# Tap pack behind the first bands, all tap products between pairs 2 and 3, hooks and last units re-placed

### What is the reference?

```python
x3 = _dwconv(x, w3, b3, 1)      # x here is _gn(input)
x5 = _dwconv(x, w5, b5, 2)
x7 = _dwconv(x, w7, b7, 3)
x_out = einsum('bchw,oc->bohw', concat([x3, x5, x7]), w_pw) + b_pw
g = mean(x_out, axis=(2, 3))
h = _mish(g @ w_a1.T + b_a1)
weights = softmax(h @ w_a2.T + b_a2)
out = input + einsum('bk,bkchw->bchw', weights, stack([x3, x5, x7]))
```

### What does the change do?

- The four quarters of the first row block go two to each of two DMA queues (SyncE 0 and 2, ScalarE 1 and 3), where it was three and one.
- The tap pack (`pack_t`) is asked for by SyncE behind the first bands, where ScalarE asked for it. ScalarE spreads it (`lane_taps`) after its three first `place` copies, where it did so before them.
- The tap products run at (2, 0), five of them, and at (3, 2), three, in one bank (7), where three ran before pair 0, two in it and three in pair 2.
- Transposes of groups 1 and 2 stand earlier or later by one to four matmuls, the statistics of set 3 and the gate's steps later by two to five, the list of ScalarE follows.
- Pairs 24 to 31 are mixed as units of 2, 2, 1, 1, 1, 1, where it was 4, 2, 1, 1. GpSimd adds the bias of four of these once unit 4 is mixed.

```diff
--- before.py
+++ after.py
@@ -60,7 +60,7 @@
 BAND_RING = 3
 
 EVICTED = 16
-UNITS = [(0, 4), (4, 4), (8, 4), (12, 4), (16, 4), (20, 4), (24, 4), (28, 2), (30, 1), (31, 1)]
+UNITS = [(0, 4), (4, 4), (8, 4), (12, 4), (16, 4), (20, 4), (24, 2), (26, 2), (28, 1), (29, 1), (30, 1), (31, 1)]
 EVICTED_UNITS = 4
 
 UNWEIGHED = 3
@@ -81,7 +81,7 @@
 CONV_BANKS = 4
 TURN_BANKS = (4, 5)
 FIRST_TURN_BANKS = (4, 5, 0, 1, 2)
-REACH_BANKS = (3, 7)
+REACH_BANKS = (7, 7)
 REACH_PARTS = (slice(0, 5), slice(5, 8))
 STAT_BANK, GATE_BANK = 6, 7
 
@@ -398,9 +398,9 @@
                 sp.dma_start(x_own[:, first:last, :], t["x_tiles"][:, first:last, :]).then_inc(x_in[n], 16)
 
             load_piece(sp, 0)
-            load_piece(sp, 1)
-            load_piece(sp, 3)
+            load_piece(sp, 2)
             load_bands(0)
+            sp.dma_start(packs["pack_t"][0:TAP_ROWS, :], t["pack_t"][0:TAP_ROWS, :]).then_inc(taps_in, 16)
             load_rows(1)
             load_rows(2)
             load_bands(1)
@@ -432,7 +432,8 @@
 
         @block.scalar
         def _(act):
-            load_piece(nc.scalar, 2)
+            load_piece(nc.scalar, 1)
+            load_piece(nc.scalar, 3)
             act.wait_ge(ones_set, 1)
             nc.scalar.activation(warm[:, :], ones[0:1, 0:1], ACT.Exp)
 
@@ -529,40 +530,37 @@
                 last.then_inc(x_biased[u], 1)
 
             zero_bands(1, 0)
-
-            act.wait_ge(piece_in[0], 16)
-            nc.scalar.dma_start(packs["pack_t"][0:TAP_ROWS, :], t["pack_t"][0:TAP_ROWS, :]).then_inc(taps_in, 16)
             zero_bands(1, 1)
+            place(0, 0)
+            place(0, 2)
+            place(0, 4)
             act.wait_ge(taps_in, 16)
             nc.scalar.copy(lane_taps[:, :, :].rearrange("t r (b c) -> t r b c", c=RC),
                            w_taps.rearrange("t (r c) -> t r c", c=RC).unsqueeze(2)
                            .broadcast_to((TAP_ROWS, NR, BC, RC))).then_inc(taps_spread, 1)
-            place(0, 0)
-            place(0, 2)
-            place(0, 4)
-            reach_part(0)
             act.wait_ge(scale_spread, 1)
             nc.scalar.copy(strip_scale[:, :], ps[:, GATE_BANK, 480:480 + RC]).then_inc(scale_copied, 1)
             evict(0)
             evict(1)
+            reach_part(0)
+            evict(2)
             reach_part(1)
-            evict(2)
-            corners(0)
             evict(3)
+            place(1, 0)
             evict(4)
-            place(1, 0)
             row_sums(0)
+            place(1, 2)
             evict(5)
             row_means()
-            place(1, 2)
+            corners(0)
+            evict(6)
+            place(1, 4)
             row_squares(0)
-            evict(6)
+            evict(7)
             row_variances()
-            place(1, 4)
-            evict(7)
             corners(1)
+            evict(8)
             place(2, 0)
-            evict(8)
             place(2, 1)
             evict(9)
             place(2, 2)
@@ -572,29 +570,29 @@
                                  bias=b_a1[:, 0:1]).then_inc(hid_copied, 1)
             evict(10)
             place(2, 4)
+            evict(11)
             act.wait_ge(gate_dve, GATE_CLAMPED)
             nc.scalar.activation(gate[:, 2, :], gate[:, 1, :], ACT.Exp).then_inc(gate_act, 1)
-            evict(11)
             evict(12)
+            evict(13)
+            place(3, 0)
             act.wait_ge(gate_dve, GATE_MAX)
             nc.scalar.activation(sm[:, 0:3], ps[:, GATE_BANK, 128:131], ACT.Exp, bias=sm[:, 4:5],
                                  accum_out=sm[:, 5:6]).then_inc(gate_act, 1)
-            evict(13)
-            place(3, 0)
             place(3, 1)
+            evict(14)
             place(3, 2)
             act.wait_ge(gate_dve, GATE_WEIGHTS)
             weigh(0)
             place(3, 3)
+            evict(15)
             place(3, 4)
-            evict(14)
-            evict(15)
             weigh(1)
             add_bias(4)
             weigh(2)
             add_bias(5)
-            add_bias(8)
-            add_bias(9)
+            add_bias(10)
+            add_bias(11)
 
         @block.gpsimd
         def _(pool):
@@ -716,8 +714,10 @@
             middle(1)
             scales(3)
             add_bias(UNWEIGHED)
-            add_bias(6)
-            add_bias(7)
+
+            pool.wait_ge(mixed, 1)
+            for u in range(6, 10):
+                add_bias(u)
 
         @block.vector
         def _(dve):
@@ -1046,8 +1046,9 @@
 
                 at = REACH_PARTS[part]
                 pe.wait_ge(taps_spread, 1)
-                if REACH_BANKS[part] == GATE_BANK:
-                    pe.wait_ge(scale_copied, 1)
+                pe.wait_ge(scale_copied, 1)
+                if part:
+                    pe.wait_ge(reach_copied, part)
                 for r in rs:
                     out = ps[:, REACH_BANKS[part], (r - at.start) * FW:(r - at.start + 1) * FW]
                     last = nc.tensor.matmul(out, lane_taps[:, r, :], tap_sel[:, :], start=True, stop=True)
@@ -1100,61 +1101,61 @@
             def between(pair, n):
 
                 at = (pair, n)
-                if at == (0, 0):
-                    reaches(0, (3, 4))
                 if at == (1, 1):
                     spread_scale()
                 if at == (2, 0):
+                    reaches(0, (0, 1, 2, 3, 4))
+                if at == (3, 2):
+                    reaches(1, (5, 6, 7))
+                if at == (2, 1):
                     group_means(1)
-                if at == (2, 1):
-                    reaches(1, (5, 6, 7))
-                if at == (2, 3):
+                if at == (3, 0):
                     group_vars(1)
+                if at == (4, 2):
+                    turn(1, 0)
                 if at == (5, 0):
-                    turn(1, 0)
+                    turn(1, 1)
                 if at == (5, 1):
                     group_means(2)
                 if at == (5, 2):
-                    turn(1, 1)
+                    turn(1, 2)
                 if at == (6, 0):
                     group_vars(2)
                 if at == (6, 1):
-                    turn(1, 2)
+                    turn(1, 3)
                 if at == (6, 3):
-                    turn(1, 3)
-                if at == (7, 1):
                     turn(1, 4)
                 if at == (9, 0):
                     turn(2, 0)
                 if at == (9, 2):
-                    group_means(3)
-                if at == (9, 3):
                     turn(2, 1)
                 if at == (10, 0):
-                    group_vars(3)
+                    group_means(3)
                 if at == (10, 1):
                     turn(2, 2)
                 if at == (10, 2):
+                    group_vars(3)
+                if at == (10, 3):
                     hidden_weights()
-                if at == (10, 3):
+                if at == (11, 0):
                     turn(2, 3)
-                if at == (11, 0):
+                if at == (11, 2):
+                    turn(2, 4)
+                if at == (12, 1):
                     gather_means()
-                if at == (11, 1):
-                    turn(2, 4)
-                if at == (11, 2):
+                if at == (12, 3):
                     hidden()
-                if at == (13, 0):
-                    logits()
                 if at == (13, 2):
                     turn(3, 0)
                 if at == (14, 0):
+                    logits()
+                if at == (14, 1):
                     turn(3, 1)
-                if at == (14, 2):
+                if at == (14, 3):
                     turn(3, 2)
-                if at == (15, 0):
+                if at == (15, 1):
                     turn(3, 3)
-                if at == (15, 2):
+                if at == (15, 3):
                     turn(3, 4)
 
             def bank_free(pair):
@@ -1165,8 +1166,6 @@
                     group = pair // PAIRS_IN_GROUP
                     for side in range(2):
                         pe.wait_ge(placed[side], items_until(turn_item(group, NG - 1), side))
-                if pair == REACH_BANKS[0]:
-                    pe.wait_ge(reach_copied, 1)
                 if CONV_BANKS <= pair < EVICTED + CONV_BANKS:
                     pe.wait_ge(evicted, pair - CONV_BANKS + 1)
                 if pair >= EVICTED and conv_bank(pair) in TURN_BANKS:
@@ -1217,7 +1216,6 @@
             for g in range(NG):
                 turn(0, g)
             group_vars(0)
-            reaches(0, (0, 1, 2))
             for pair in range(PAIRS):
                 convolve(pair)
```

### What did one profiled run look like?

How to read it: one execution, slowest core, us unless ns; L and a number is a source line. 1 busy time by engine, 2 the same in 40 slices (tenths; PEclk the granted TensorE clock), 3 DMA queues, 4 the chain that set the end, 5 groups by cost and what they waited for, 6 DMA issues and landing times.

```text
span 69.0 us, 1336 instructions; the slowest of 8 cores (67.2 to 69.0 us)
## 1 busy us (share of the span) xinstructions
PE 64.0 (93%) x420; PEld 61.8 (90%) x420; DVE 48.2 (70%) x120; ACT 40.2 (58%) x111; POOL 27.6 (40%) x60
## 2 busy tenths in 40 slices
PE   3999999999999998999889999999999999999910
PEld 3998999999999996999679899999999999999900
DVE  3986643936395979986946189989967739177970
ACT  2991364355879799267515337999999993000000
POOL 6791563950698499999300009920000000000000
PEclk9999999999999999999999999999999999999998
DMA  0779789999999999999920660018418798300431
GB/s 0 241 136 240 166 266 345 266 305 326 371 293 315 343 311 342 356 293 339 338 114 5 166 191 0 0 47 233 87 42 202 214 324 327 129 31 0 152 114 38
DMA packets 5110, 13.80 MB, mean 200 GB/s; under 512 B 912, under 2 KB 1904, under 8 KB 4848
## 3 DMA queue, kind: packets, MB, share of 16 engines
q1 hardware_dynamic: 4848, 13.52, 64.0%
q10 hardware_dynamic: 256, 0.21, 1.0%
HBM read 11.63 MB, written 2.10 MB: 199 GB/s over the span
## 4 chain that ended last, share of the span: by engine, by line
PE 72%; POOL 11%; DVE 9%; issue 4%; POOLq 0%; DVEq 0%
PE ps L1197 48%; PE ps L1070 10%; PE ps L1206 8%; DVE x_own L951 5%; POOL strips L650 3%; PE ps L1053 3%; POOL strips L660 2%; POOL prod L688 2%; POOL strips L646 1%; PE ps L1013 1%; DVE xT L366 1%; POOL scale L633 1%; POOL feats L668 1%; DVE bn L727 1%; DVE prod L816 1%
## 5 line engine op out<-in xcount | busy, mean ns | idle before, releaser
L1197 PE MATMUL ps<-bands,xT 128*128 128x192 f32 x256 | 47.6, 330 | 0.3 <-ACT xT L366 0.3
L1197 PEld LDWEIGHTS ps<-bands,xT 128*128 128x128 f32 x256 | 40.9, 189 | 0.7 <-ACT xT L366 0.6
L951 DVE SCALAR_TENSOR_TENSOR x_own<-ps,wt,x_own 128x512 f32<-128x512 f32 (+2 forms) x18 | 10.2, 572 | 4.7 <-ACT x_own L528 2.2
L1070 PE MATMUL ps<-ident,xn 128*128 128x128 f32 x72 | 12.1, 303 | 0.0
L366 ACT COPY xT<-ps 128x512 f32<-128x512 f32 (+1 forms) x15 | 8.0, 550 | 5.8 <-PE ps L1070 5.8
L1070 PEld LDWEIGHTS ps<-ident,xn 128*128 128x128 f32 x72 | 10.3, 159 | 0.4
L951 DVE SCALAR_TENSOR_TENSOR x_own<-y_own,wt,x_own 128x512 f32<-128x512 f32 x9 | 8.3, 935 | 0.2
L514 ACT ACTIVATE mix<-y_own,bmix,wt 128x64 f32<-128x64 f32 x24 | 8.3, 437 | 0.0
L727 DVE BATCH_NORM_STATS2 bn<-rows 128x6 f32<-128x512 f32 x12 | 7.7, 677 | 0.0
L701 POOL TENSOR_TENSOR x_own<-x_own,bmix 128x512 f32<-128x512 f32 (+1 forms) x3 | 3.9, 1321 | 8.0 <-DVE bmix L942 8.0
L1206 PE MATMUL ps<-ones_sb 128*128 128x128 f32 x24 | 6.0, 439 | 1.0 <-POOL ones_sb L601 1.0
(11 more groups left out here) (92 smaller groups left out, 52.8 us busy)
## 6 DMA issues: line engine op xcount, KB each, us to landing
rows<-x_rows_dram SPq DMA_DIRECT2D x7, 512.0 KB, 9.8
bands<-bands_dram SPq DMA_DIRECT2D x16, 168.0 KB, 4.5
bands<-bands_dram SPq DMA_DIRECT2D x16, 132.0 KB, 4.6
x_own<-x_tiles_dram SPq DMA_DIRECT2D x2, 1024.0 KB, 9.9
out_dram<-x_own SPq DMA_DIRECT2D x7, 256.0 KB, 4.1
rows<-x_rows_dram SPq DMA_DIRECT2D x3, 128.0 KB, 2.7
pack_g_sb<-pack_g_dram SPq DMA_DIRECT2D x1, 333.5 KB, 12.3
rows<-x_rows_dram ACTq DMA_DIRECT2D x1, 128.0 KB, 2.8
```

The source lines that it names most:

```text
L951: return nc.vector.scalar_tensor_tensor(own, branch(u, k), wt[:, k:k + 1], own, ALU.mult, ALU.add)
L1070: last = nc.tensor.matmul(ps[:, bank, n * P:(n + 1) * P], xn[:, group, at:at + WIN], ident[:, :], start=True, stop=True, is_transpose=True)
L1197: ins = nc.tensor.matmul(out[:, half, :, :, :], xT[:, c, 2 * BC * role:2 * BC * role + P], rhs, start=(role == 0), stop=(role == 1))
```

### How long did it take before?

| | us |
|---|---|
| median of 3 runs | 70.93 (70.92 to 75.2) |
| the profiled execution's own time | 70.72 |
| its span, slowest core (all: 67.2 to 69.0) | 69.0 |
| PE busy | 64.0 (93%) |
| DVE busy | 48.2 (70%) |
| ACT busy | 40.2 (58%) |
| POOL busy | 27.6 (40%) |
| granted TensorE clock, means of the cores | 0.992 to 1.000 |

### Faster or slower?

Run time went down by 2.7%.

The changed kernel is faster: ratio 0.9733 of the kernel before, 95% interval 0.968 to 0.9787, which is 69.0 us where before took 70.93. Repeated on another occasion the ratio was 0.9756 (0.9722 to 0.979), 68.90 us median against 70.69. The ratio and the two times are those of the executions near each kernel's fastest: besides the two at 69.0 the changed kernel had 70.40 and 70.08 us, and before had 75.2 and 73.74 besides 70.92 and 70.93.

The account below looks back on a forecast made before the run. The prediction took TensorE to bound the kernel, busy 64.0 of 69.0 us. Its terms, start -0.2, pair 0 +0.4, middle -0.7 and tail -0.1, summed to -0.6, giving 70.3 us, range 69.6 to 71.1.

Parts of the forecast that it names:

- TensorE bounds the kernel: Whole kernel: TensorE is busy 64.0 of 69.0 us, so only its idle time, its start and the tail can move.
- Start, -0.2: First row loads: two quarters on each queue land the last quarter earlier, where VectorE idled 0.25 us; -0.2 us.
- Pair 0 and the tap products, +0.4: Ahead of pair 0: without three tap products it starts about 0.3 us earlier, but some 0.7 returns later; +0.4 us.
- The two waits in the middle, -0.7: TensorE's idle 0.29 us ahead of pair 8 and 0.43 us ahead of the channel means both go; -0.7 us together.
- The gate's weights 0.9 us later, absorbed by VectorE: Gate: weights, made at 40.03, come about 0.9 us later; VectorE's 1.01 us idle before the first PSUM unit absorbs most.
- Tail, -0.1: After pair 31, TensorE's last work, three VectorE steps follow; mixing single units saves about 0.1 us.
- The way to the other side: At pair 24: a first unit mixed 2 us later makes TensorE wait about 1.1 us; 71.6 us, still short of 2%.

Follow-up runs that it names:

- the later hooks alone: Kernel before with only the placement of transposes, statistics and gate steps from pair 4 on, and ScalarE's list, as in the changed kernel: 69.88 us, ratio 0.9886.

### Why the prediction came out right in direction and mostly wrong in size

The forecast was 70.3 us (69.6 to 71.1), 0.6 below before, within 2% with a chance of 0.83. Measured were 69.0 us and a ratio of 0.9733 (0.968 to 0.9787), 1.9 us, below the range and in the class that was given 0.13. **The main cause of the measured outcome: with the four first loads shared two and two between the DMA queues, cores that go on at TensorE's low rate until 10 us became rare, from 106 of 416 core executions to 4 of 80.** The time is that of the slowest of eight cores, and before nearly every execution had such a core. With nothing but the first loads put back into the changed kernel, 24 of 96 cores were at the low rate and the median was 70.37 us, where the changed kernel takes 69.01 (all ten executions) and the kernel before 70.75 (52 executions): about 1.4 of 1.7 us, and the rest of the change is worth 0.4. By means, leaving out what took 71 us and more, it is 70.06 against 69.34 and 70.59: 0.7 of 1.25 us. Either way the loads are the larger part. Between executions of one kind, with such a core or without, the whole change is worth only 0.4 and 0.8 us, near the 0.6 of the forecast.

Point by point:

- **TensorE bounds the kernel.** Held: behind the wait ahead of pair 0 its timeline shows no wait up to the last pair, on any of the eight cores.
- **Start, -0.2: the step that failed.** The forecast took 0.2 us off because VectorE idled 0.25 us for the last of the four first loads, on the one core shown. As a gain for every core that was near: the mean matmul comes 0.5 us earlier on half of them and no earlier on the rest. But the core it was read from was itself one at the low rate, with eighteen transposes in 3.73 us where the seven others took 2.15 or 2.16, and the forecast took that as given and gave no term to how often it happens. A second core would have shown 1.6 us between the two kinds at the end of the transposes. That such a core would become rare could not be read from one trace. The Trainium skill, "TensorE: Matmul & The Clock Gate", section "Part 1: The HAM clock gate (the "warmup" mystery)", says that the number of slow matmuls at the start varies from run to run with the phase at kernel start; the trace agrees (2.15 and 3.73 us for the same eighteen). The same section puts the ramp at under 1% of a typical span; here a core that stays low costs an execution 1.0 us of 69.8 in the kernel before and 1.5 of 68.9 in the changed one, 1.4 and 2.1%, and the measurement decides.
- **Pair 0 and the tap products, +0.4** (pair 0 starts 0.3 earlier without the three products ahead of it, which come back later as 0.7). The mechanism held, a wait of 0.45 for ScalarE's last copy, but the size was +0.6 on the slowest core: with this part alone the kernel took 71.36 us against 70.69, ratio 1.0105 (1.005 to 1.0159). The mis-sized term is the 0.3: pair 0 starts 0.73 us behind the first variance matmul where it was 0.86, only 0.13 earlier, while the products come back in full.
- **The two waits in the middle, -0.7** (0.29 ahead of pair 8 and 0.43 ahead of the channel means, both to go). The mechanism held, the size was -0.95: with the later hooks alone the kernel took 69.88 us, ratio 0.9886 (0.9843 to 0.993), and the time from first variance matmul to last pair went from 54.96 to 54.0. The idle times in brackets, 0.29 and 0.43, understate what the waits cost from start to start, 0.45 and 0.5. The two errors nearly cancel, which is luck: -0.35 for both where -0.3 was forecast, and 54.96 to 54.51, -0.45, is what the traces of two low-rate cores show.
- **The gate's weights 0.9 us later, absorbed by VectorE.** They came 1.4 us later (at 41.44 where it was 40.03), and this was absorbed: the first unit from PSUM is mixed from 51.67, where it was 52.05.
- **Tail, -0.1.** Nothing: 3.26 us from the last matmul to the end where it was 3.24. The units of pairs 24 to 29 were made smaller, but the last two were single pairs already. The units were not run alone.
- **The way to the other side, a wait of TensorE at pair 24 for a unit mixed too late,** did not occur.

The parts of the middle waits and of the tap products were thus forecast well only in their sum, and the loads' part was too small by a factor of seven by medians, of three to four by means.

What stays open: which event in the start keeps a core at the low rate. In the traces of before TensorE's rate rises either by 6.3 us or only about 10, while two cores of the changed kernel still rose at about 7 us. This is one of them:

```profile
5.76 1.20 PE L1205 MATMUL ps<-ones_sb 128*128 128x128 f32 x4
6.76 2.32 PE L1071 MATMUL ps<-ident,xn 128*128 128x128 f32 x18
```

That fits a start that is 0.5 us earlier on half of the cores, but no run took the parts of the start one by one. Why the loads help more within the whole change (1.4 us by medians) than alone (0.53) is shown in part. Alone, ScalarE's copy of the tap pack still stands ahead of the copies that pair 0 needs and waits 1.16 to 2.51 us for its own load, so pair 0 starts no earlier than before, 10.3 us on average on both kernels' cores at the full rate, where the changed kernel has 9.7. There the cores that are not at the low rate reach 68.4 us, against 67.4 at most in eight of the ten executions of the changed kernel, so fewer low-rate cores uncover less. The tap pack's move, which alone costs time, may thus be what lets the loads pay; the two together without the rest were not run.

### What carries over to other kernels?

When the metric is the slowest of eight cores, read the first ten microseconds of several cores before summing anything: the slowest core is the unlucky one, and its start may be an accident that a small edit makes rare or common. Compare the duration of one fixed group of matmuls across cores; a factor of 1.6 to 1.8 was a low-rate core here, and its frequency over executions is a term of the sum. A TensorE wait is best priced from start to start against the same group elsewhere, since the idle time in brackets came out a seventh to a third too small here.

### What did the runs show of the hardware?

- A core's TensorE can go on at its lower rate until about 10 us although it is never idle in its records: one core of the kernel before shows no wait between 1.05 and 10.8 us, while cores with waits of 0.3 to 0.6 us there, and one without any until 6.9, rose by 6.3. The profile's granted clock column read 1.00 in those stretches; only the durations (1.20 against 0.69 us for four matmuls) gave it away.
- Asking for the last of four 128 KB loads 0.44 us earlier, at 1.68 us, together with the other split over the two queues, had the first statistics done 0.5 us earlier on half of the cores and no earlier on most of the others. The Trainium skill, "DMA: Bandwidth & Descriptors", section "Issuing engines are not separate DMA queues", says that issuing from several engines saves only the sequencer's time to issue; the time to issue in the traces (1.32 us for three requests from one engine, 0.89 for two) agrees. Here an edit that saves 0.44 us of it moved the median by 1.4 us, through the low-rate cores.
